# Opening gather pass of a four-layer graph network: four comparisons of 64 columns on VectorE in place of one of 256

**Profiler page.** How to read it: one execution, slowest core, us unless ns; L and a number is a source line. 1 busy time by engine, 2 the same in 40 slices (tenths; PEclk the granted TensorE clock), 3 DMA queues, 4 the chain that set the end, 5 groups by cost and what they waited for, 6 DMA issues and landing times.

```text
span 6571.8 us, 93285 instructions
## 1 busy us (share of the span) xinstructions
PE 4452.9 (68%) x24058; PEld 3455.6 (53%) x24058; DVE 2797.2 (43%) x9919; ACT 1075.2 (16%) x2081; POOL 4092.0 (62%) x3656
## 2 busy tenths in 40 slices
PE   2467667666666665999989977777766777533333
PEld 1345555544444444988876655555555566433333
DVE  7966565677777774322236412212112222122222
ACT  2521111122222222111113311111100000000000
POOL 2356666488888885744445466666566666566666
PEclk6556666666766766999999978887876666555555
DMA  6622222266655655744457734444333333221121
GB/s 159 212 73 78 77 78 78 68 101 99 103 97 98 102 99 156 225 144 128 125 180 254 255 121 133 132 134 131 124 110 111 113 110 111 77 52 51 51 52 50
DMA packets 569637, 764.27 MB, mean 116 GB/s; under 512 B 87625, under 2 KB 468064, under 8 KB 558608
## 3 DMA queue, kind: packets, MB, share of 16 engines
q0 software_dynamic: 190256, 287.00, 20.6%
q1 hardware_dynamic: 327884, 422.38, 20.2%
q10 hardware_dynamic: 51334, 52.94, 2.4%
HBM read 526.51 MB, written 235.79 MB: 116 GB/s over the span
## 4 chain that ended last, share of the span: by engine, by line
PE 34%; issue 18%; DMA 11%; DVE 11%; POOL 11%; another core or an unknown queue 10%; DVEq 3%; ACT 1%; POOLq 0%; ACTq 0%; SPq 0%
PE PS L2500 10%; DMA part<-ring,cur 10%; PE PS L2370 9%; POOL ring L944 7%; PE PS L2411 6%; POOL part L966 3%; DVE ACC_B L1754 2%; PE PS L2637 2%; PE PS L2401 2%; DVE ACC_B L1752 1%; DVE SCR L1781 1%; DVE QSEL L1775 1%; PE PS L2577 1%; PE PS L2579 1%
## 5 line engine op out<-in xcount | busy, mean ns | idle before, releaser
L2370 PE MATMUL PS<-QSEL,ring 128*128 128x64 f32 x7436 | 1409.7, 344 | 675.0 <-issue 331.4
L2370 PEld LDWEIGHTS PS<-QSEL,ring 128*128 128x128 f32 x7436 | 1373.6, 261 | 889.0 <-issue 680.1
L966 POOL DMA_INDIRECT part<-ring,cur x625 | 1007.0, 1611 | 251.1 <-issue 152.4
L944 POOL DMA_INDIRECT ring<-tab_l3a,SRC x625 | 593.6, 950 | 357.5 <-issue 198.4
L944 POOL DMA_INDIRECT ring<-tab_l3b,SRC x625 | 592.5, 948 | 358.8 <-issue 212.0
L944 POOL DMA_INDIRECT ring<-tab_l,SRC x593 | 588.5, 992 | 345.7 <-issue 157.8
L944 POOL DMA_INDIRECT ring<-tab_l3c,SRC x625 | 590.4, 945 | 330.8 <-issue 205.5
L2335 PE MATMUL PS<-ACC_B 128*128 128x320 f16 x2568 | 632.2, 415 | 109.3 <-issue 91.1
L1794 DVE TENSOR_TENSOR ACC_B<-ACC_B,PS 128x128 f32 (+1 forms) x314 | 79.9, 254 | 1402.0 <-remote 1017.6
L2411 PE MATMUL PS<-XM,SCR 128*128 128x512 f32 x960 | 577.2, 733 | 23.3 <-issue 12.6
L2432 PE MATMUL PS<-SCR,SEL 128*32 128x128 f32 x1250 | 275.8, 402 | 419.2 <-DVE SCR L1830 338.2
(11 more groups left out here) (493 smaller groups left out, 6552.9 us busy)
## 6 DMA issues: line engine op xcount, KB each, us to landing
ring<-pairs_d SPq DMA_DIRECT2D x60, 1280.0 KB
pairs_d<-ACC_B ACTq DMA_DIRECT2D x320, 160.0 KB
SCR<-pairs_d SPq DMA_DIRECT2D x40, 1280.0 KB
SCR<-in_src SPq DMA_DIRECT2D x128, 320.0 KB
tab_l3a<-SCR SPq DMA_DIRECT2D x40, 1024.0 KB, 4.4
tab_l3b<-SCR SPq DMA_DIRECT2D x40, 1024.0 KB
ACC_A<-pairs_d SPq DMA_DIRECT2D x20, 1280.0 KB
tab_l3c<-SCR SPq DMA_DIRECT2D x40, 512.0 KB
```

The costliest lines, as they stand in the source:

```text
L944: pool.indirect_dma_start(gathered(p, slot), None, tab[p][:, :], bass.IndirectOffsetOnAxis(SRC[:, t:t + 1], 0)).then_inc(sem(f"pair_in{slo ...
L966: pool.indirect_dma_start(part_d[m][:, :], bass.IndirectOffsetOnAxis(cur[:, s:s + 1], 0), ring[:, s, 0:D], None, compute_op=ALU.add).then_ ...
L2370: ins = mm(PS[:, s, ch * QWIN:(ch + 1) * QWIN], rows, hot, start=e == 0 and ch == 0, stop=e == end, skip_group_check=True)
```

**Old kernel.**

| what | before |
|---|---|
| time, median of 3 runs | 6575.76 us (6569.11 to 6583.4) |
| profiled execution: its time, its span | 6573.5 us, 6571.8 us |
| granted TensorE clock, mean of the span | 0.715 |
| busy over the span: PE, DVE, POOL, ACT | 4452.9, 2797.2, 4092.0, 1075.2 us |
| first and last selection of the opening pass (line 1781) start at | 357.6 and 1283.8 us |
| DVE busy between 400 and 1290 us | 539.92 us of 890 |

**Task.**

```python
w = ex / (denom[dst] + 1e-16)
out = jax.ops.segment_sum(h[src] * w[:, None], dst, num_segments=N)
return out + bias
...
deg = jax.ops.segment_sum(jnp.ones((src.shape[0],), x.dtype), dst, num_segments=n)
```

**Modification.** The comparison of a quad is made by four tensor-scalar operations, one for each tile, each of 128 x 64 with the tile's column of `QREL` as its per-partition scalar, in place of one tensor-tensor operation of 128 x 256 with both inputs broadcast. The result is the same bf16 tile; the product with the weights stays one operation of 256 columns. The wait between the two stays, on the last of the four.

```diff
-                        there = iotaQ[:, :].unsqueeze(1).to_broadcast([P, QUAD, QWIN])
-                        at = cols(QREL, g, QUAD).unsqueeze(2).to_broadcast([P, QUAD, QWIN])
-                        hot = QHOT if c["degrees"] else QSEL
-                        vec.tensor_tensor(hot[:, s, :, :], there, at, ALU.is_equal).then_inc(sem("s_hot"), 1)
+                        for e in range(QUAD):
+                            ins = vec.tensor_scalar(QHOT[:, s, e, :], iotaQ[:, :], QREL[:, bass.ds(g * QUAD + e, 1)], None, ALU.is_equal)
+                        ins.then_inc(sem("s_hot"), 1)
                         dve.wait_ge(sem("s_hot"), k * (QUADS + AHEAD) + g + 1)
-                        vec.tensor_tensor(QSEL[:, s, :, :], hot[:, s, :, :], cols(c["wt"], g, QUAD).unsqueeze(2).to_broadcast([P, QUAD, QWIN]), ALU.mult) \
+                        vec.tensor_tensor(QSEL[:, s, :, :], QHOT[:, s, :, :], cols(c["wt"], g, QUAD).unsqueeze(2).to_broadcast([P, QUAD, QWIN]), ALU.mult) \
                             .then_inc(sem("s_ready"), 1)
```

**Effect.** Change in run time: +0.15%.

The changed kernel took 6590.07 us (median of 33 runs, 6579.86 to 6598.67), the kernel before 6578.51 us beside it (33 runs, 6568.69 to 6588.98). The ratio is 1.0015 with a 95% interval of 1.001 to 1.0021: slower, by about 10 us, a third of the 31 us that were forecast. The profiled execution has a span of 6579.9 us after 6571.8 us, at a granted clock of 0.716 after 0.715, so the clock is no part of the story.

A forecast was written before the change was run, and what follows sets the result against it. The prediction took VectorE and TensorE handing work to each other in the opening pass as the bound: 80 unabsorbed selections x 0.45 us = 36 us, cut to 31 us for TensorE's slack, giving 6607 us, range 6583 to 6640 us.

The forecast's parts named there:

- the four comparisons take longer than the one: Opening pass: each selection grows 0.33 to 0.6 us, estimate 0.45 us, adding 72 us to VectorE's busy time over 159 selections.
- the other half of the selections are on the path: Opening pass: 80 of 149 additions have little or no wait, so 0.45 us each delays TensorE; 36 us bound, 31 us taken.
- it came out slower at all: Whole kernel: later factors for TensorE make it slower by over 0.2%, chance 0.74; 6607 us predicted.
- The counter-case: Opening pass: TensorE's products and dense steps set the cycle; 3.3 us waits absorb the loss, about 6579 us; within 0.2%, chance 0.21.

**Why the prediction was right about the way and wrong about the size.**

The main cause of the small loss, 10 us for 62 us of added work, is that VectorE's waits for TensorE in the opening pass take up nearly all the work that is added to it: in the kernel before they come to 240.0 us from 398 to 1290 us, 6.5 us in each turn of four quads, against 1.6 us of added work a turn. Comparisons of 256 columns put in beside the old ones show it: with 66 us of them in all, one in every selection, the kernel took 1.0010 times the time of before (1.0001 to 1.0019), and with 132 us of them 1.0011 times (1.0002 to 1.0021).

- **That the four comparisons take longer than the one: right.** I put the growth of a selection at 0.45 us from a similar operation of the later passes, which kept the engine busy for 0.25 us. Measured: four took 0.805 us and the one 0.417 us, so 0.39 us a selection, 62 us in all and not 72 us.
- **That the other half of the selections are on the path: wrong, and this is the step that failed.** I counted 149 additions from 398 to 1290 us of which 69 had a wait for TensorE, took the other 80 to pass on their 0.45 us, 36 us, and kept 31 us of it. A selection with no wait directly behind it is not thereby on the path. When two more comparisons were put only into the quads with no wait behind them, 66 us in all, the kernel became 1.0014 times as long (1.0005 to 1.0023), 9 us (3 to 15 us); the count would have asked for 66 us less some slack. The waits of the other quads gave the rest back. Put into the quads with the long waits, the same 66 us cost nothing measurable (0.9991 to 1.001).
- **That it came out slower at all: right, but not for the reason given.** The reason given was the 80 selections on the path. The candidates left are the small rest that the waits do not take up and idle time from address work, which the sum did not hold. So the right way is in part luck.
- **The counter-case was the better model.** I had named it as the way to no slowdown, 3 us over before: the waits of every second quad also take up what the quad before them lost. The changed kernel came out about 10 us over before, nearer to these 3 us than to the forecast 31 us. In its trace VectorE's idle time ahead of the addition is 156.8 us where it was 240.0 us.
- **A term that the sum had not got: the addresses.** Each of the four comparisons finds its column by a register, and the sequencer of VectorE computes that. In the changed kernel VectorE stood idle for 35.0 us ahead of instructions that wait for nothing, 0.8 us in the kernel before. Three comparisons of a single column, added to the old kernel with such addresses, brought 48.2 us of that idle time and a ratio of 1.0027 (1.0015 to 1.0039); with fixed addresses the same three brought 1.9 us and 1.0006 (0.9997 to 1.0015).
- **What stays open.** With fixed addresses in its four comparisons the changed kernel lost 0.11% (0.03 to 0.2%), as it stands 0.15% (0.10 to 0.21%); these can't be told apart, so how the 10 us divide between busy time and address work isn't settled. Nor is it whether the idle time comes from the address operations as such or from the length of the loop: the kernels without it have 273 to 297 VectorE records in an iteration, those with it 313 to 353. If it is the length, loading of code does not show as the reason: from 398 to 1290 us the DMA queues that carry instructions moved 14 packets in the kernel before and 13 in the changed one, 12 with the three one-column comparisons by register and 13 with fixed addresses. Nor was it found what sets the length of a turn instead: it held while VectorE's busy share in the middle of the pass went from 60% to 71% (two more comparisons of 256 columns in every selection). A candidate that was not tested is GpSimd, which issues the gathers of the rows and waits for TensorE as often as VectorE does; its waits are in the last part.

The Trainium skill, in "Advanced Engine Details and Errata", section "Sequencer and Instruction Queues", says that a sequencer runs control instructions itself while engine instructions wait in a queue, eight deep for VectorE. The traces agree in that address operations and comparisons stand as separate records, and in that VectorE idled for 0.52 us right behind an address operation of 0.70 us; no run here shows the depth.

**What to carry to other kernels.**

An engine that goes without a wait at one place is not on the path there, if it waits somewhere else in the same cycle: compare the work that is added in a whole turn (here 1.6 us) with the waits of the whole turn (6.5 us), and expect most of it to vanish until these waits are nearly used up. They were when eight comparisons of 64 columns were made for each quad: of 240.0 us of idle time ahead of the additions 39.9 us were left, and the kernel took 1.0062 times as long. When one operation is split into several in a loop, count the address operations too, and look in the trace after for "issue" ahead of instructions that wait for nothing. To tell the cost of the addresses from that of the operations, add the same count of tiny operations once with register addresses and once with fixed ones; the loop is then shorter by the address operations too, and that difference stays.

**What was not expected of the hardware.**

- Small operations are mostly a fixed part. By medians, from kernels on two chips, a comparison of one column took 206 ns and one of 64 columns 249 ns in the tensor-scalar form, 43 ns for 63 columns; the tensor-tensor form went from a mean of 216 ns at 64 columns to 417 ns at 256, 1.05 ns a column. The Trainium skill, in "VectorE: DVE Perf Modes", section "The perf-mode tier table (the rule you actually need)", gives float32 tensor-scalar operations on SBUF twice the rate of tensor-tensor ones. The two slopes, 0.68 and 1.05 ns a column, agree in the direction; their ratio is 1.5 and not 2. The tensor-scalar form gains nothing at 64 columns: four of the tensor-scalar form kept the engine busy for 0.805 us, four of the other for 4 x 91.9 / 576 = 0.64 us.
- TensorE's signals often came long after the modelled ends of its matmuls. From the timeline of the changed kernel:

```profile
772.80 0.67 PE L2369 MATMUL PS<-QSEL,ring 128*128 128x64 f32 x2
...
773.27 0.26 PE L2371 MATMUL PS<-SCR,ones_h 128*128 128x64 bf16 x1
773.29 0.94 POOL L944 DMA_INDIRECT ring<-tab_l,SRC  x1 [0.30 <-issue]
773.30 0.44 DVE L1782 TENSOR_TENSOR QSEL<-SCR,WGT 128x256 f32<-128x256 bf16 x1
...
777.06 0.69 ACT L1058 CAST ACC_B<-PS 128x640 f16<-128x640 f32 x1 [8.28 <-remote]
777.33 0.22 DVE L1791 TENSOR_TENSOR XM<-XM,PS 128x64 f32 x1 [3.58 <-remote]
```

The quad's last matmul ends at 773.53 us by the model, and VectorE, which waits for it, goes on at 777.33 us; ScalarE, which waits for an earlier span, starts at 777.06 us. The records of the two semaphores' updates stand at 777.11 and 776.95 us, so the signals themselves were late. These late signals are what the profile calls "remote", and they make most of the waits that took up the added work. What delays them was not tried. GpSimd, which issues the gathers of the rows, waits for the same signals. Its waits in the kernel before, from 398 to 1290 us:

```profile
POOL ring L944 <- remote: 151.0, 69, 2.4
POOL ring L944 <- issue: 148.1, 483, 0.6
```

The 69 waits of the first line are as many as VectorE's 69 ahead of its additions. In the same stretch VectorE went on 69 times after idling for over 1 us for a signal over 2 us late; each time GpSimd had ended an issue 1.1 to 1.9 us before, stood idle, and issued the next gather 0.55 to 0.57 us after. Eight issues, 1.25 us apart at the median, and one wait of 2.2 us make up the 12.2 us in which two quads passed. So the turn may be set by the gathers and TensorE's answer to them, with VectorE well off that cycle; no run here changed the gathers.
